# Reordered stage entries (MLP 0, layer-1 attention, MLP 1) and a three-part last store in a two-layer conditioned transformer kernel

## The diff under test

TensorE's first step of MLP 0 runs the output transposes of the last attention group and `fold_qk` ahead of the first `up` chunk of group 1 and `project0` ahead of the other chunks; ScalarE copies the transposed output after the first Gelu and no longer after the fourth. At the entry of attention 1 ScalarE gets one activation with Exp on a single column ahead of the sums of squares, and VectorE runs the softmax bias ahead of the modulation. At the entry of MLP 1 the first `up` chunk stands ahead of the waits for attention 1. The last group's tiles 2 and 3 get a PSUM bank, an addition and a store each.

```diff
@@ block.sync
-            for half in range(2):
-                sp.wait_ge(x_updated, 4 * NG + 1 + half)
-                tiles = slice(NT - TG + 2 * half, NT - TG + 2 * half + 2)
+            for part, tiles in enumerate((slice(NT - 4, NT - 2), slice(NT - 2, NT - 1), slice(NT - 1, NT))):
+                sp.wait_ge(x_updated, 4 * NG + 1 + part)
                 sp.dma_start(ov[:, tiles, :], X[:, tiles, :]).then_inc(out_done, 16)
-            sp.wait_ge(out_done, 16 * (NG + 1))
+            sp.wait_ge(out_done, 16 * (NG + 2))
@@ block.vector, attention1
                 if first:
                     move_v1(g, p)
                     update(1, 7, 1)
+                    softmax1(g)
                     modulate(2 * NG + g + 2, p)
-                    softmax1(g)
                     normalise1(g, p)
                     return
@@ block.vector, end
-            for half in range(2):
-                dve.wait_ge(y_ready, 4 * NG + half)
-                lo, hi = 2 * half, 2 * half + 2
-                dve.tensor_tensor(X[:, NT - TG + lo:NT - TG + hi, :], by_tile(bank[6 + half][:, :])[:, lo:hi, :],
+            for part, (lo, hi, y) in enumerate(((0, 2, bank[6]), (2, 3, bank[7]), (3, 4, bank[5]))):
+                dve.wait_ge(y_ready, 4 * NG + part)
+                dve.tensor_tensor(X[:, NT - TG + lo:NT - TG + hi, :], by_tile(y[:, :])[:, lo:hi, :],
                                   by_tile(xg[:, 1, :])[:, lo:hi, :], ALU.add).then_inc(x_updated, 1)
@@ block.scalar, mlp
-                    gelus(m, p)
                     if first and phase == 1:
+                        gelus(m, p, (0,))
                         move_o(7, 1)
+                        gelus(m, p, (1, 2, 3))
+                    else:
+                        gelus(m, p)
+                    if first and phase == 1:
                         lo = W_AT["W1_1"][0]
                         act.dma_start(W[:, lo:], weights[:, lo:]).then_inc(wmlp1_in, 16)
@@ block.scalar, between MLP 0 and attention 1
             group_steps(act, mlp(1))
+            act.activation(warm[:, :], minus_half[:, 0:1], ACT.Exp)
             sum_squares(2 * NG + 3, 1, range(TG))
@@ block.tensor, down
-            def down(phase, g, p, y=(y_ps, y_ps)):
+            def down(phase, g, p, y=(y_ps,) * TG):
...
-                    if y[0] is not y_ps and t == TG // 2:
+                    if y[0] is not y_ps and t >= TG // 2:
                         last.then_inc(y_ready, 1)
                     for n in range(NC):
-                        last = pe.matmul(y[t // 2][:, P * t:P * (t + 1)], gT[:, p, n, P * t:P * (t + 1)],
+                        last = pe.matmul(y[t][:, P * t:P * (t + 1)], gT[:, p, n, P * t:P * (t + 1)],
                                          w(f"W2_{phase // 2}", n), start=(n == 0), stop=(n == NC - 1))
@@ block.tensor, mlp
                     if first and phase == 1:
                         rows_T(NG + 2, 0)
+                        output_T(7, 1)
+                        fold_qk()
                         up(1, 1, 1, (0,))
-                        output_T(7, 1)
-                        up(1, 1, 1, (1,))
                         project0(7, 1)
-                        up(1, 1, 1, (2, 3))
+                        up(1, 1, 1, (1, 2, 3))
                         return
                     elif first:
+                        pe.wait_ge(wmlp1_in, 16)
+                        up(phase, g, p, (0,))
                         pe.wait_ge(v1_moved, NG)
                         pe.wait_ge(bias1_ready, NG)
-                        pe.wait_ge(wmlp1_in, 16)
-                        up(phase, g, p, (0, 1, 2))
+                        up(phase, g, p, (1, 2))
                         pe.wait_ge(x_updated, 3 * NG)
                         up(phase, g, p, (3,))
                     elif not (phase == 1 and isinstance(g, int) and g == 1):
                         up(phase, g, p)
-                    else:
-                        fold_qk()
@@ block.tensor, end
-            down(3, 7, 1, (bank[6], bank[7]))
+            down(3, 7, 1, (bank[6], bank[6], bank[7], bank[5]))
```

## The program it belongs to

```python
def layer0(x, c):
    shift_a, scale_a, gate_a, shift_m, scale_m, gate_m = split(silu(c) @ Wt + bt, 6)   # one row per sequence
    h = layernorm(x, g1, be1) * (1 + scale_a) + shift_a
    x = x + gate_a * (attention(h, Wqkv, bqkv, heads=16) @ Wproj + bproj)
    h = layernorm(x, g2, be2) * (1 + scale_m) + shift_m
    return x + gate_m * (gelu(h @ W1 + b1) @ W2 + b2)          # W1: 128 x 512, W2: 512 x 128

def layer1(x, c):
    h = film(rmsnorm(x, norm1_w), c, film1_w, film1_b)
    x = x + softmax((h @ q_w + q_b) @ (h @ k_w + k_b).T * 128 ** -0.5) @ (h @ v_w + v_b) @ proj_w + proj_b
    h = film(rmsnorm(x, norm2_w), c, film2_w, film2_b)
    return x + gelu(h @ mlp_w1 + mlp_b1) @ mlp_w2 + mlp_b2

out = layer1(layer0(x, cond), cond)
```

## The kernel as it stood

| what | value |
|---|---|
| time, median of 3 runs | 246.54 us (246.4 to 246.68) |
| the profiled execution | 246.01 us, span 244.2 us |
| TensorE busy | 231.7 us, 95% of the span |
| VectorE / ScalarE / GpSimd busy | 167.5 / 158.7 / 153.9 us |
| granted TensorE clock, mean | 0.999 of full speed |
| entry of MLP 0 / attention 1 / MLP 1 in the span | about 97 / 151 / 183 us |

### Its profile

One profiled execution on the slowest core, in us unless ns is written; L12 is line 12 of the kernel. 1 busy time (PEld: TensorE's weight loads), 2 busy tenths in 40 slices (PEclk: granted clock), 3 DMA queues, 4 the chain that ended last, 5 costly groups with the idle time before them and its releaser, 6 DMA issues.

```text
span 244.2 us, 10157 instructions
## 1 busy us (share of the span) xinstructions
PE 231.7 (95%) x3871; PEld 173.1 (71%) x3871; DVE 167.5 (69%) x519; ACT 158.7 (65%) x396; POOL 153.9 (63%) x173
## 2 busy tenths in 40 slices
PE   5899899999999999799999999989999999999995
PEld 5785577877877876487765677855774766677775
DVE  7799788989989999257545566469998455553102
ACT  5379877877778657935664355998978665554340
POOL 4385765775955958666667566999994545553410
PEclk9999999999999999999999999999999999999999
DMA  6943334334246451424343332000000134343112
GB/s 181 337 138 104 104 114 129 112 110 141 95 130 197 115 167 61 132 69 134 102 125 90 110 97 75 23 3 5 0 3 3 43 105 130 114 129 99 30 46 86
DMA packets 26813, 24.33 MB, mean 100 GB/s; under 512 B 3104, under 2 KB 20256, under 8 KB 26784
## 3 DMA queue, kind: packets, MB, share of 16 engines
q1 hardware_dynamic: 25920, 21.70, 29.1%
q10 hardware_dynamic: 864, 2.24, 2.8%
HBM read 14.63 MB, written 7.73 MB: 92 GB/s over the span
## 4 chain that ended last, share of the span: by engine, by line
PE 63%; DVE 8%; issue 8%; ACT 8%; POOL 5%; DMA 3%; SPq 2%; ACTq 1%; DVEq 1%; POOLq 0%
PE y_trio L1349 11%; PE pair L1137 6%; PE bank L1215 4%; PE pair L1185 4%; ACT xhat L890 3%; PE bank L1137 3%; PE y_trio L1197 3%; PE y_trio L1137 3%; PE y_trio L1236 3%; POOL rstd L385 3%; PE bank L1105 3%; PE pair L1152 3%; PE bank L1144 3%; PE pair L1364 3%; DVE stats L576 2%
## 5 line engine op out<-in xcount | busy, mean ns | idle before, releaser
L1349 PEld LDWEIGHTS y_trio<-W,Kx 128*128 128x128 f32 x496 | 57.7, 192 | 6.4 <-issue 6.4
L890 ACT ACTIVATE xhat<-X,shift,rstd 128x128 f32 (+1 forms) x88 | 36.9, 484 | 38.0 <-POOL shift L387 38.0
L1349 PE MATMUL y_trio<-W,Kx 128*128 128x128 f32 x496 | 58.1, 275 | 0.0
L398 POOL TENSOR_TENSOR h<-hA,B 128x512 f32<-128x512 f32 x31 | 32.5, 1047 | 30.2 <-DVE hA L619 24.7
L385 POOL TENSOR_TENSOR rstd<-v_sb,minus_half 128x4 f32<-128x4 f32 x24 | 24.5, 1020 | 13.9 <-DVE v_sb L596 8.0
L1137 PE MATMUL pair<-h,W 128*128 128x512 f32 x62 | 29.4, 592 | 0.0
L406 POOL TENSOR_TENSOR Ss<-Sc,smax 128x512 f32<-128x512 f32 x16 | 16.8, 1049 | 17.8 <-DVE smax L648 17.8
L613 DVE STREAM_TRANSPOSE xT<-xhat 128x512 f32<-128x512 f32 x12 | 8.5, 711 | 26.3 <-ACT xhat L890 26.3
L421 POOL TENSOR_TENSOR yG<-yG,gate 128x512 f32<-128x512 f32 x16 | 20.3, 1270 | 5.6 <-DVE yG L630 3.7
L423 POOL TENSOR_TENSOR X<-X,yG 128x512 f32 (+1 forms) x16 | 20.7, 1295 | 2.2 <-POOL yG L421 1.8
L1137 PEld LDWEIGHTS pair<-h,W 128*128 128x128 f32 x62 | 11.5, 190 | 13.4 <-issue 13.4
(11 more groups left out here) (171 smaller groups left out, 504.2 us busy)
## 6 DMA issues: line engine op xcount, KB each, us to landing
turned_scratch<-xT SPq DMA_DIRECT2D x12, 256.0 KB, 2.0
hTs<-turned_scratch SPq DMA_DIRECT2D x48, 64.0 KB, 2.0
values_scratch<-Vs SPq DMA_DIRECT2D x8, 288.0 KB, 2.2
Vx<-values_scratch SPq DMA_DIRECT2D x32, 72.0 KB
gate<-gates_scratch SPq DMA_DIRECT2D x8, 256.0 KB
gate<-gates_scratch SPq DMA_DIRECT2D x32, 64.0 KB, 2.1
out<-X SPq DMA_DIRECT2D x7, 256.0 KB, 2.3
Kx<-Ks SPq DMA_DIRECT2D x24, 64.0 KB, 2.3
```

Of the source, the lines that this page charges most:

```text
L398: pool.tensor_tensor(by_seq(h[:, p, :]), by_seq(hA[:, p, :]), B[:, seqs(gg)].unsqueeze(2).broadcast_to([P, GB, L]), ALU.add).then_inc(h_re ...
L890: last = act.activation(to, from_, ACT.Identity, bias=shift[:, p, t:t + 1], scale=rstd[:, p, t:t + 1])
L1349: last = pe.matmul(y[t // 2][:, P * t:P * (t + 1)], gT[:, p, n, P * t:P * (t + 1)], w(f"W2_{phase // 2}", n), start=(n == 0), stop=(n == N ...
```

## A guess before measuring

The prediction took TensorE, busy 95% of the span, to bound the kernel, with a ring of VectorE, GpSimd and ScalarE setting MLP 0's end. Terms: -1.8 + 0.2 - 0.2 - 0.3 = -2.1 us, so 244.4 us, range 243.7 to 245.6.

## Timing with the edit

New time over old: 0.994, so faster.

The changed kernel takes 244.78 us (median of 13 runs) against 246.4 us before (13 runs); the ratio is 0.994, with a 95% interval of 0.9926 to 0.9954. The span of the profiled execution goes from 244.2 to 242.6 us. Ratios compare fast runs alone, and one run told of here, of 246.74 us at a granted clock of 0.993, was slow and is left out.

A forecast was written before the change was run, and what follows sets the result against it.

The forecast's parts named there:

- The gap of TensorE and the ring of MLP 0: Entry of MLP 0: down product some 0.9 us earlier, VectorE's transpose 1.95 us earlier, 1.8 us gained at the stage's end.
- The entry of attention 1: Exp table load of 1.28 us only moves earlier in ScalarE's work, saving nothing; the added activation costs about 0.2 us.
- The strongest way to slower: Table load delays attention's squares and queries 1.5 us, GpSimd nearly full, MLP 0 gain meets another wait: 247.1 us; slower 0.04.
- The entry of MLP 1: Entry of MLP 1: the first chunk no longer waits 0.23 us for VectorE, counted as 0.2 us gained.
- the end: End of the kernel: halved last addition saves 0.15 us, the smaller store perhaps as much again, together 0.3 us.

## Afterwards

### Why the prediction held in time and range, and failed at the entry of attention 1

The main cause of the gain is the weight fold of layer 1, moved into TensorE's idle time ahead of MLP 0. VectorE had waited 1.36 us for it, and behind that wait stood the transpose that starts a ring of VectorE, GpSimd and ScalarE through MLP 0 (in a ring each engine waits for another's result, turn after turn). With the transpose 2.1 us earlier the first product of attention 1 comes 1.93 us earlier; with the fold alone put back, 1.42 us of that were lost again and the kernel took 246.48 us against 246.51 for the kernel before, measured beside it. The fold isn't alone in this: the output projection of the last attention group, whose result VectorE takes ahead of the copies, was moved up too, and with the fold put back VectorE still reached the copies 1.38 us earlier than in the kernel before. No run moves the fold without the projection. About half of the 1.93 us was then given back: two edits at the entry of attention 1 cost 1.04 us.

- **The gap of TensorE and the ring of MLP 0 (forecast: down product 0.9 us, transpose 1.95 us earlier, 1.8 us at the end of the stage).** Right in mechanism, with the last term 0.13 us too small. Counted from the Gelu table load, the first down product came 0.90 us earlier (6.53 for 7.43 us) and the transpose 2.13 (5.75 for 7.88). Both rest on rows of the profile before: what the copies waited for, and when the normalised rows were ready. The transpose's term is off by a slip: those rows, 104.96 and 102.90 us, are 2.06 us apart and not 1.95. The forecast also passes over VectorE's wait of 3.94 us for the output projection, ahead of the copies. With the projection where it was, VectorE could have begun the transpose only at 103.59 us, an estimate from rows before (104.95 less the copies' wait of 1.36), and not at 102.90. Of the 1.93 us won at the end of the stage, 0.90 are the earlier start, and 1.03 were won between the first and the seventh down product, where the ring had held TensorE. With the edits of MLP 0 alone, 1.93 us were won at the entry of attention 1 and 1.89 were left at the end.
- **The entry of attention 1 (forecast: 0.2 us lost, for the added activation).** This step failed. It cost 1.04 us. ScalarE's own row went as foreseen: the load takes the same 1.28 us, and the added activation puts the squares behind it back by another 0.1 us. The step looked no further than ScalarE's own row and the bias. But the squares behind the load are what GpSimd's power (the instruction that makes `rstd`) waits for. Their sum came 1.51 us later within the stage, and in the kernel before it had been ready only 0.73 us ahead of that power; so the power, which had stood without a wait, now waited 0.82 us. Both times stood in rows before: the sum was ready at 156.05 us, and the power began at 156.78. And the softmax bias put ahead of VectorE's modulation made GpSimd wait another 0.33 us. From there GpSimd works without a gap until it scales the rows of the next group, and TensorE waited 0.80 us for those. In the kernel before, with these two edits alone, the stretch up to MLP 1 grew by 1.09 us and the kernel took 248.02 us, slower by 0.59% (0.41 to 0.76). Either edit undone by itself gave back about 0.4 us of 1.04: GpSimd's waits for ScalarE and for VectorE stand one behind the other, and the first takes up part of the second. Without the added activation the wait for VectorE was 0.66 us, with it 0.33.
- **The strongest way to slower (the load puts the squares back, GpSimd is nearly full, the lead runs into another wait: 247.1 us).** Its mechanism happened in part, and with the edit of VectorE, which it doesn't name, it cost 1.04 us: the squares were put back by the 1.5 us foreseen, but GpSimd had 0.73 of them to spare. It swallowed about half of the lead; with the two edits of attention 1 left out, 1.90 of the 1.93 us reach the entry of MLP 1.
- **The entry of MLP 1 (0.2 us) and the end (0.3 us).** Right for MLP 1, and a little small for the end. In the changed kernel with both edits of attention 1 undone, the first product of MLP 1 came 0.24 us earlier than in the kernel before with the edits of MLP 0 alone (84.73 against 84.97 us from the load); neither has the edits of attention 1, and the first alone has that of the entry of MLP 1. From the start of the last addition to the end of the span it was 2.24 us for 2.67, so 0.43: 0.13 of it the smaller addition (forecast 0.15), 0.30 the store and what follows (forecast 0.15).

Sum of the parts: -1.93 + 1.04 - 0.24 - 0.43 = -1.56 us, and the measured stretch from the load to the end shrank by 1.53 (145.60 for 147.13). Forecast were -2.1 us and 244.4 us; measured are 244.78 against 246.4. That the time came this close is partly luck: the entry of attention 1 cost 0.84 us more than forecast, and the other three terms together gave 0.30 us more.

The Trainium skill, page "ScalarE: Activation LUTs", section "What ACT_TABLE_LOAD costs", gives a switch of the set about 1283 ns for the load and about 1380 ns for a drain. The trace agrees on the load (1.28 us in every case), and shows no drain beside it: the load at 152.57 us begins 0.01 us after the activation ahead of it ends (150.91 + 1.65), and the next one starts at 153.87, 0.02 us behind it. Here the measured 1.28 us is the price.

### What to carry to other kernels

Moving an instruction to another place in the row of an engine that has no gap can cost time though that row stays as long: list the results that are pushed back, the engine that waits for each, and how much that engine has to spare. Where a copy on another engine waits for a small product and a ring of work stands behind that copy, the place of the product counts for more than its length: here a fold of 0.4 us was worth 1.4 us. Reorderings at several entries are best measured apart: the bundle was 0.6% faster and hid a pair that by itself made the kernel 0.6% slower.

### What the runs showed of the hardware

In the ring of MLP 0 one tiny VectorE instruction on 4 columns takes either 0.22 us or 0.82 to 0.91 us. The long ones end together with GpSimd's addition of the shift; during the short one GpSimd stood idle. VectorE of the changed kernel, and GpSimd below it, from the timeline:

```profile
104.67 0.22 DVE L591 SCALAR_TENSOR_TENSOR sqm<-mv,kind 128x4 f32<-128x4 f32 x1
...
119.29 0.91 DVE L591 SCALAR_TENSOR_TENSOR sqm<-mv,kind 128x4 f32<-128x4 f32 x1
...
127.02 0.83 DVE L591 SCALAR_TENSOR_TENSOR sqm<-mv,kind 128x4 f32<-128x4 f32 x1 [0.23 <-DVE mv L583]
```

```profile
105.23 1.02 POOL L384 TENSOR_TENSOR rstd<-v_sb,minus_half 128x4 f32<-128x4 f32 x1 [0.63 <-DVE v_sb L595]
...
119.14 1.05 POOL L397 TENSOR_TENSOR h<-hA,B 128x512 f32<-128x512 f32 x1 [1.04 <-DVE hA L618]
...
126.78 1.05 POOL L397 TENSOR_TENSOR h<-hA,B 128x512 f32<-128x512 f32 x1 [1.69 <-DVE hA L618]
```

119.29 + 0.91 = 120.20 and 119.14 + 1.05 = 120.19; 127.02 + 0.83 = 127.85 and 126.78 + 1.05 = 127.83. GpSimd's idle time before its row at 105.23 reaches back to 104.60, and the short one runs from 104.67 to 104.89. The long ones are some 0.6 to 0.7 us longer in a turn of the ring. The Trainium skill, page "GPSIMD Engine Reference", section "Specifications", says that GpSimd shares its SBUF interfaces with VectorE and contends with VectorE instructions that have two SBUF inputs, as this one has. The trace agrees, as far as the ends of these rows go; no run here took the overlap away, so that it is the cause is argued and not shown.
